# Decoder layer on 8 cores: new instruction orders for TensorE, VectorE, ScalarE and GpSimd

**Profile.** How to read it: one execution, slowest core, us unless ns; L and a number is a source line. 1 busy time by engine, 2 the same in 40 slices (tenths; PEclk the granted TensorE clock), 3 DMA queues, 4 the chain that set the end, 5 groups by cost and what they waited for, 6 DMA issues and landing times.

```text
span 180.4 us, 4015 instructions; the slowest of 8 cores (177.5 to 180.4 us)
## 1 busy us (share of the span) xinstructions
PE 165.2 (92%) x1378; PEld 134.9 (75%) x1378; DVE 134.1 (74%) x355; ACT 117.5 (65%) x301; POOL 99.5 (55%) x139
## 2 busy tenths in 40 slices
PE   7769678999999898989999999999898999999992
PEld 6658566667877766847789788878685888898891
DVE  1589846988887989898596478877879967475563
ACT  2667654976874576556677967676654467787860
POOL 4535513596099588604357466568723455465752
PEclk9999988999999999999999999999999999999998
DMA  5733953344623006000000000000000100000001
GB/s 138 201 146 91 194 198 104 87 115 110 245 50 81 25 5 241 24 4 2 4 2 0 0 0 4 2 0 4 0 0 2 58 0 4 0 0 2 0 4 60
DMA packets 8700, 9.95 MB, mean 55 GB/s; under 512 B 784, under 2 KB 8016, under 8 KB 8272
## 3 DMA queue, kind: packets, MB, share of 16 engines
q1 hardware_dynamic: 7312, 8.68, 16.8%
q10 hardware_dynamic: 1368, 1.02, 2.0%
HBM read 5.99 MB, written 0.52 MB: 36 GB/s over the span
## 4 chain that ended last, share of the span: by engine, by line
PE 63%; DVE 14%; DMA 6%; POOL 5%; ACT 5%; issue 3%; SPq 1%; ACTq 1%; POOLq 0%; DVEq 0%
PE pY L1079 12%; PE pV L974 5%; DMA stacks<-split 4%; PE pS L931 4%; PE pV L1079 3%; PE pH L1053 3%; PE pT L960 3%; PE pX L854 3%; PE pH L1055 3%; PE pH L1054 3%; PE pU L1053 3%; PE pU L1055 3%; PE pU L1054 3%; DMA xl<-x_dram 3%; DVE mx L712 2%
## 5 line engine op out<-in xcount | busy, mean ns | idle before, releaser
L505 POOL TENSOR_TENSOR xw<-qr,xw 128x512 f32<-128x512 f32 x17 | 22.0, 1292 | 16.7 <-ACT qr L628 8.8
L505 POOL TENSOR_TENSOR xw<-kr,xw 128x512 f32<-128x512 f32 x16 | 20.5, 1284 | 18.4 <-ACT kr L628 15.9
L1079 PE MATMUL pY<-w_d,xn1T 128*128 128x128 f32 x212 | 28.4, 276 | 0.8 <-ACT kr L630 0.8
L1079 PEld LDWEIGHTS pY<-w_d,xn1T 128*128 128x128 f32 x212 | 27.0, 191 | 2.8 <-issue 1.4
L712 DVE TENSOR_REDUCE mx<-pS 128x4 f32<-128x512 f32 x32 | 21.9, 685 | 8.4 <-PE pS L931 8.4
L824 DVE SCALAR_TENSOR_TENSOR th<-th,pH 128x512 f32<-128x512 f32 x27 | 18.4, 683 | 12.5 <-ACT th L605 12.2
L560 ACT ACTIVATE PT<-pT 128x512 f32<-128x512 f32 x32 | 19.1, 596 | 8.5 <-PE pT L960 8.3
L605 ACT ACTIVATE th<-pH 128x512 f32<-128x512 f32 x27 | 16.4, 609 | 10.4 <-PE pH L1055 10.4
L628 ACT ACTIVATE qr<-pY,comb 128x128 f32<-128x128 f32 x60 | 17.2, 374 | 5.9 <-PE pY L1079 5.9
L830 DVE SCALAR_TENSOR_TENSOR xn1T<-th,pU 128x512 f32<-128x512 f32 x27 | 18.5, 687 | 2.6 <-PE pY L1079 1.7
L960 PE MATMUL pT<-stacks 120*128 120x128 bf16 x128 | 15.1, 220 | 1.0 <-ACT PT L560 1.0
(11 more groups left out here) (210 smaller groups left out, 424.3 us busy)
## 6 DMA issues: line engine op xcount, KB each, us to landing
stacks<-split SPq DMA_DIRECT2D x20, 128.0 KB
gate_raw<-gate_dram SPq DMA_DIRECT2D x1, 1152.0 KB, 8.8
up_raw<-up_dram SPq DMA_DIRECT2D x1, 1152.0 KB, 7.9
w_d<-down_dram SPq DMA_DIRECT2D x1, 1152.0 KB, 5.8
xl<-x_dram SPq DMA_DIRECT2D x4, 128.0 KB, 4.8
stacks<-split ACTq DMA_DIRECT2D x4, 128.0 KB
ctxs<-ctxT_dram SPq DMA_DIRECT2D x1, 480.0 KB, 5.4
stacks<-bias_rows_dram SPq DMA_DIRECT2D x3, 128.0 KB
```

Of the source, the lines that this page charges most:

```text
L505: pool.tensor_tensor(so_far, yw[i % 2], so_far, ALU.add).then_inc(s.acc_ok, 1)
L1079: last = pe.matmul(bank[:, q * SEQ:(q + 1) * SEQ], gb[:, i % 2, q * SEQ:(q + 1) * SEQ], w_d[:, e, :], start=True, stop=True)
```

**Starting point.**

| what | value |
|---|---|
| time before, median of 3 runs | 182.34 us (182.22 to 182.61) |
| the profiled execution's own time | 182.23 us |
| its span on the slowest core, core 3 | 180.4 us (cores: 177.5 to 180.4) |
| TensorE matmul busy | 165.2 us (92%) |
| VectorE busy | 134.1 us (74%) |
| ScalarE busy | 117.5 us (65%) |
| GpSimd busy | 99.5 us (55%) |
| chain that ended last | PE 63%, DVE 14%, DMA 6%, POOL 5%, ACT 5% |

**Reference program.**

```python
x = x + attn(layernorm(x))          # 16 heads of 8, rope on q and k, position bias, causal softmax, out_w, out_b
x = x + xattn(layernorm(x), ctx)    # one head over 120 context rows, masked by length, W, b
x = x + ffn(layernorm(x))           # router picks 4 of 16 experts (2 of 4 groups), silu(h) * u, plus 2 shared experts
# x: (64, 128, 128) float32, ctx: (64, 120, 128)
```

**Patch.** Four of the five lists are replaced by lists of the same steps in another order, with the same step on the same engine. The 28 `KW` matmuls ahead of `S.0` stay 28. SyncE's list, and so the order of its DMAs, and all code that the steps run are as they were. Below is the beginning of each list, old and new; the lists go on to the last experts.

```diff
--- before.py
+++ after.py
@@ -75,45 +75,42 @@
 TENSOR_ORDER = steps("""
-    KW.3 A1.0 KW.8 AK.0 A1.1 AQ.0 AV.0 AQ.1 A1.2 KW.7 VW.0 AV.1 AK.1 KW.3 AQ.2 AK.2 A1.3 KW.7 S.0 KW.5 S.1 KW.4 AV.2 S.2 AQ.3 S.3 S.4 M.0 VW.1 S.5
-    T.0 AK.3 T.1 V.0 S.6 KW.2 T.2 KW.1 S.7 V.1 T.3 S.8 M.1 V.2 V.3 S.9 T.4 C1.0 S.10 T.5 V.4 S.11 C2.0 T.6 S.12 V.5 C3.0 M.2 T.7 S.13 KW.1 KW.2 V.6
-    V.7 KW.2 S.14 T.8 C1.1 C4.0 S.15 T.9 C2.1 C5.0 V.8 S.16 T.10 C3.1 M.3 V.9 S.17 T.11 V.10 S.18 T.12 C4.1 V.11 C6.0 S.19 KW.1 T.13 KW.1 C5.1 S.20
-    V.12 C7.0 T.14 S.21 V.13 KW.1 KW.1 T.15 S.22 C6.1 C1.2 V.14 V.15 C7.1 S.23 C2.2 M.4 C1.3 AV.3 C3.2 C2.3 C3.3 KW.3 M.5 S.24 KW.8 T.16 S.25 KW.1
...
+    A1.0 AK.0 AQ.0 KW.3 A1.1 KW.8 KW.7 AK.1 AQ.1 KW.3 AV.0 A1.2 VW.0 AV.1 AQ.2 KW.7 AK.2 S.0 A1.3 S.1 AQ.3 S.2 S.3 KW.5 S.4 M.0 AV.2 S.5 T.0 VW.1 T.1
+    S.6 KW.4 V.0 V.1 S.7 T.2 S.8 AK.3 M.1 S.9 T.3 KW.2 V.2 S.10 V.3 T.4 S.11 C1.0 T.5 V.4 S.12 T.6 KW.1 M.2 S.13 V.5 C2.0 T.7 S.14 V.6 C3.0 V.7 T.8
+    S.15 C1.1 T.9 M.3 S.16 V.8 C2.1 T.10 S.17 C3.1 V.9 T.11 S.18 KW.1 KW.2 V.10 T.12 KW.2 V.11 C4.0 S.19 T.13 C5.0 C4.1 V.12 S.20 T.14 C5.1 C6.0 V.13
+    S.21 KW.1 T.15 C6.1 C7.0 KW.1 S.22 V.14 C1.2 C7.1 V.15 M.4 AV.3 S.23 C1.3 C2.2 C2.3 C3.2 S.24 C3.3 M.5 T.16 KW.1 KW.1 KW.3 T.17 V.16 S.25 C4.2
...
 """)
 
 VECTOR_ORDER = steps("""
-    A0.0 A0.1 N1.0 FL.2 FL.3 N1.1 A0.2 AK.0 AQ.0 A3.0 N1.2 A4.0 A0.3 AQ.1 FL.6 N1.3 AK.1 AQ.2 AK.2 A3.1 S.0 FL.7 S.1 S.2 S.3 A4.1
-    A3.2 S.4 M.0 AQ.3 S.5 AK.3 S.6 FL.10 S.7 A4.2 S.8 M.1 S.9 FL.11 S.10 C1.0 S.11 S.12 C3.0 S.13 M.2 N2.0 S.14 C1.1 S.15 A3.3
-    C5.0 S.16 C3.1 S.17 M.3 N2.1 S.18 S.19 A4.3 C5.1 S.20 S.21 C7.0 S.22 C1.2 C7.1 S.23 C1.3 M.4 N3.0 C3.2 N3.1 C3.3 S.24 N2.2 N2.3
...
+    A0.0 FL.2 N1.0 FL.3 FL.6 A0.1 AK.0 N1.1 AQ.0 A3.0 A0.2 FL.7 A4.0 AK.1 N1.2 A0.3 AQ.1 FL.10 N1.3 A3.1 FL.11 AQ.2 S.0 S.1 S.2 AK.2 S.3 A4.1 A3.2
+    S.4 M.0 AQ.3 S.5 S.6 S.7 A4.2 S.8 S.9 M.1 S.10 AK.3 S.11 C1.0 S.12 S.13 M.2 S.14 C3.0 S.15 A3.3 C1.1 S.16 S.17 M.3 C3.1 N2.0 S.18 N2.1 S.19 C5.0
+    A4.3 S.20 C5.1 S.21 C7.0 C7.1 S.22 M.4 C1.2 C1.3 S.23 N3.0 C3.2 N3.1 C3.3 M.5 S.24 N2.2 N2.3 S.25 C5.2 C5.3 S.26 S.27 C7.2 C7.3 S.28 N3.2 N3.3
...
 """)
 
 SCALAR_ORDER = steps("""
-    FL.0 A1.0 FL.1 A1.1 AV.0 B3.0 A3.0 B4.0 ST.0 A4.0 A1.2 ST.3 FL.4 VW.0 A3.1 AV.1 B3.1 FL.5 A3.2 ST.6 A1.3 B4.1 B3.2 A4.1 ST.9 FL.8
-    M.0 FL.9 T.0 VW.1 T.1 A4.2 B4.2 T.2 W.0 T.3 M.1 A3.3 U.0 T.4 T.5 B3.3 C2.0 T.6 W.1 T.7 M.2 U.1 T.8 C4.0 A4.3 T.9
-    C2.1 W.2 T.10 M.3 P2.0 T.11 B4.3 T.12 C4.1 C6.0 U.2 T.13 AV.2 P2.1 T.14 T.15 C6.1 U.3 M.4 C2.2 C2.3 MD.4 W.3 M.5 W.4 AV.3
...
+    FL.0 A1.0 FL.1 FL.4 B3.0 A3.0 B4.0 A1.1 A4.0 ST.0 ST.3 AV.0 B3.1 A1.2 FL.5 AV.1 FL.8 A1.3 B4.1 A3.1 A3.2 ST.6 A4.1 A4.2 ST.9 B3.2 B4.2 M.0 VW.0
+    W.0 T.0 W.1 T.1 VW.1 W.2 T.2 FL.9 M.1 T.3 U.0 T.4 B3.3 T.5 AV.2 T.6 C2.0 M.2 T.7 A3.3 U.1 T.8 T.9 M.3 B4.3 C2.1 T.10 T.11 A4.3 T.12 C4.0 U.2 T.13
+    C4.1 P2.0 T.14 P2.1 C6.0 W.3 C6.1 T.15 W.4 U.3 M.4 MD.4 C2.2 C2.3 W.5 M.5 T.16 AV.3 T.17 C4.2 C4.3 T.18 P2.2 P2.3 C6.2 C6.3 MD.5 T.19 U.4 T.20
...
 """)
 
 POOL_ORDER = steps("""
-    MS.0 A0.0 XK.0 A0.1 A0.2 A3.0 A4.0 A0.3 A3.1 MK.0 A4.1 M.0 A3.2 MK.1 MK.2 MK.3 MK.4 M.1 MK.5 W.0 A4.2 A3.3 M.2 XB.0 XB.1 N2.0
-    M.3 N2.1 C6.0 XW.0 W.1 XW.1 W.2 C6.1 A4.3 M.4 N3.0 XB.2 N3.1 M.5 N2.2 N2.3 XW.2 XW.3 W.3 C6.2 C6.3 M.6 N3.2 N3.3 W.4 W.5
...
+    A0.0 A0.1 MS.0 A3.0 A0.2 A4.0 MK.0 XK.0 A0.3 A3.1 A3.2 A4.1 M.0 A4.2 XB.0 W.0 MK.1 MK.2 M.1 M.2 W.1 W.2 A3.3 XW.0 M.3 XB.1 XB.2 MK.3 N2.0 N2.1
+    XW.1 A4.3 MK.4 C6.0 C6.1 M.4 W.3 W.4 N3.0 N3.1 M.5 XW.2 N2.2 N2.3 W.5 C6.2 C6.3 XW.3 N3.2 N3.3 M.6 M.7 F.0 N2.4 F.1 N2.5 F.2 XW.4 MK.5 XW.5 F.3
...
 """)
```

More of the change, by code:

```diff
@@ L82 @@
[L82 to L85, removed]
@@ L86 @@
-    E.21 F.19 E.22 F.20 E.23 E.24 F.21 F.22 E.25 F.23 E.26 E.27 F.24 F.25 E.28 F.26 E.29 F.27 F.28 E.30 E.31 F.29 F.30 E.32 F.31 E.33 E.34 F.32 F.33
-    E.35 F.34 F.35
+    A1.0 AK.0 AQ.0 KW.3 A1.1 KW.8 KW.7 AK.1 AQ.1 KW.3 AV.0 A1.2 VW.0 AV.1 AQ.2 KW.7 AK.2 S.0 A1.3 S.1 AQ.3 S.2 S.3 KW.5 S.4 M.0 AV.2 S.5 T.0 VW.1 T.1
+    S.6 KW.4 V.0 V.1 S.7 T.2 S.8 AK.3 M.1 S.9 T.3 KW.2 V.2 S.10 V.3 T.4 S.11 C1.0 T.5 V.4 S.12 T.6 KW.1 M.2 S.13 V.5 C2.0 T.7 S.14 V.6 C3.0 V.7 T.8
+    S.15 C1.1 T.9 M.3 S.16 V.8 C2.1 T.10 S.17 C3.1 V.9 T.11 S.18 KW.1 KW.2 V.10 T.12 KW.2 V.11 C4.0 S.19 T.13 C5.0 C4.1 V.12 S.20 T.14 C5.1 C6.0 V.13
@@ new lines @@
+    S.21 KW.1 T.15 C6.1 C7.0 KW.1 S.22 V.14 C1.2 C7.1 V.15 M.4 AV.3 S.23 C1.3 C2.2 C2.3 C3.2 S.24 C3.3 M.5 T.16 KW.1 KW.1 KW.3 T.17 V.16 S.25 C4.2
+    C4.3 T.18 C5.2 C5.3 S.26 KW.8 C6.2 S.27 C6.3 V.17 C7.2 C7.3 T.19 KW.1 S.28 KW.2 KW.1 KW.7 KW.1 V.18 V.19 S.29 T.20 L3.0 S.30 M.6 C1.4 T.21 R.0
+    S.31 E.0 V.20 V.21 T.22 T.23 E.1 V.22 V.23 C2.4 F.0 T.24 M.7 C1.5 E.2 C2.5 T.25 C3.4 F.1 V.24 T.26 C3.5 V.25 V.26 T.27 E.3 F.2 T.28 E.4 F.3 V.27
+    E.5 C4.4 C4.5 F.4 C5.4 C5.5 V.28 T.29 E.6 T.30 V.29 F.5 C6.4 E.7 F.6 T.31 C7.4 E.8 F.7 C6.5 V.30 E.9 F.8 V.31 C7.5 C1.6 E.10 F.9 C1.7 E.11 C2.6
@@ L88 @@
+    C2.7 F.10 C3.6 C3.7 E.12 F.11 E.13 C4.6 C4.7 F.12 C5.6 C5.7 E.14 C6.6 F.13 C6.7 C7.6 C7.7 E.15 F.14 E.16 F.15 L3.1 E.17 R.1 F.16 E.18 E.19 E.20
+    F.17 F.18 F.19 E.21 F.20 E.22 E.23 F.21 E.24 F.22 E.25 F.23 F.24 E.26 E.27 F.25 E.28 F.26 E.29 F.27 F.28 E.30 E.31 F.29 E.32 F.30 E.33 F.31 F.32
+    E.34 F.33 E.35 F.34 F.35
 """)
 VECTOR_ORDER = steps("""
-    A0.0 A0.1 N1.0 FL.2 FL.3 N1.1 A0.2 AK.0 AQ.0 A3.0 N1.2 A4.0 A0.3 AQ.1 FL.6 N1.3 AK.1 AQ.2 AK.2 A3.1 S.0 FL.7 S.1 S.2 S.3 A4.1
-    A3.2 S.4 M.0 AQ.3 S.5 AK.3 S.6 FL.10 S.7 A4.2 S.8 M.1 S.9 FL.11 S.10 C1.0 S.11 S.12 C3.0 S.13 M.2 N2.0 S.14 C1.1 S.15 A3.3
@@ L93 @@
-    C5.0 S.16 C3.1 S.17 M.3 N2.1 S.18 S.19 A4.3 C5.1 S.20 S.21 C7.0 S.22 C1.2 C7.1 S.23 C1.3 M.4 N3.0 C3.2 N3.1 C3.3 S.24 N2.2 N2.3
-    M.5 S.25 C5.2 C5.3 S.26 S.27 C7.2 C7.3 S.28 N3.2 N3.3 S.29 S.30 C1.4 M.6 L3.0 S.31 K0.0 K1.0 E.0 K2.0 E.1 C1.5 M.7 K3.0 E.2
-    C3.4 E.3 N2.4 C3.5 E.4 N2.5 E.5 E.6 C5.4 C5.5 E.7 E.8 C7.4 C7.5 E.9 N3.4 N3.5 E.10 C1.6 C1.7 E.11 C3.6 C3.7 E.12 N2.6 N2.7
-    E.13 C5.6 C5.7 E.14 C7.6 C7.7 E.15 N3.6 N3.7 E.16 L3.1 E.17 K0.1 K1.1 E.18 K2.1 E.19 E.20 K3.1 E.21 E.22 E.23 E.24 E.25 E.26 E.27
@@ L97 @@
-    E.28 E.29 E.30 E.31 E.32 E.33 E.34 E.35 F.34 F.35 G.35
+    A0.0 FL.2 N1.0 FL.3 FL.6 A0.1 AK.0 N1.1 AQ.0 A3.0 A0.2 FL.7 A4.0 AK.1 N1.2 A0.3 AQ.1 FL.10 N1.3 A3.1 FL.11 AQ.2 S.0 S.1 S.2 AK.2 S.3 A4.1 A3.2
+    S.4 M.0 AQ.3 S.5 S.6 S.7 A4.2 S.8 S.9 M.1 S.10 AK.3 S.11 C1.0 S.12 S.13 M.2 S.14 C3.0 S.15 A3.3 C1.1 S.16 S.17 M.3 C3.1 N2.0 S.18 N2.1 S.19 C5.0
+    A4.3 S.20 C5.1 S.21 C7.0 C7.1 S.22 M.4 C1.2 C1.3 S.23 N3.0 C3.2 N3.1 C3.3 M.5 S.24 N2.2 N2.3 S.25 C5.2 C5.3 S.26 S.27 C7.2 C7.3 S.28 N3.2 N3.3
@@ L98 @@
+    S.29 S.30 L3.0 C1.4 M.6 K0.0 K1.0 E.0 S.31 K2.0 E.1 M.7 C1.5 K3.0 E.2 C3.4 E.3 C3.5 E.4 N2.4 N2.5 E.5 C5.4 C5.5 E.6 E.7 E.8 C7.4 E.9 C1.6 C7.5
+    E.10 C1.7 N3.4 N3.5 E.11 C3.6 C3.7 E.12 N2.6 N2.7 E.13 C5.6 C5.7 E.14 C7.6 C7.7 E.15 N3.6 N3.7 E.16 L3.1 E.17 K0.1 K1.1 E.18 K2.1 E.19 E.20 K3.1
+    E.21 E.22 E.23 E.24 E.25 E.26 E.27 E.28 E.29 E.30 E.31 E.32 E.33 E.34 E.35 F.34 F.35 G.35
 """)
 SCALAR_ORDER = steps("""
-    FL.0 A1.0 FL.1 A1.1 AV.0 B3.0 A3.0 B4.0 ST.0 A4.0 A1.2 ST.3 FL.4 VW.0 A3.1 AV.1 B3.1 FL.5 A3.2 ST.6 A1.3 B4.1 B3.2 A4.1 ST.9 FL.8
@@ L102 @@
-    M.0 FL.9 T.0 VW.1 T.1 A4.2 B4.2 T.2 W.0 T.3 M.1 A3.3 U.0 T.4 T.5 B3.3 C2.0 T.6 W.1 T.7 M.2 U.1 T.8 C4.0 A4.3 T.9
-    C2.1 W.2 T.10 M.3 P2.0 T.11 B4.3 T.12 C4.1 C6.0 U.2 T.13 AV.2 P2.1 T.14 T.15 C6.1 U.3 M.4 C2.2 C2.3 MD.4 W.3 M.5 W.4 AV.3
-    T.16 C4.2 C4.3 T.17 P2.2 P2.3 C6.2 MD.5 C6.3 T.18 T.19 W.5 T.20 U.4 L3.0 M.6 T.21 R.0 MD.6 T.22 E.0 T.23 E.1 T.24 U.5 M.7
-    F.0 C2.4 T.25 E.2 MD.7 T.26 C2.5 T.27 F.1 E.3 T.28 F.2 E.4 U.6 F.3 E.5 C4.4 T.29 F.4 E.6 C4.5 F.5 E.7 P2.4 P2.5 T.30
-    F.6 E.8 C6.4 C6.5 F.7 T.31 E.9 F.8 E.10 U.7 F.9 E.11 C2.6 C2.7 F.10 E.12 F.11 E.13 C4.6 C4.7 F.12 E.14 P2.6 P2.7 C6.6 C6.7
@@ L107 @@
-    F.13 E.15 F.14 E.16 L3.1 F.15 E.17 R.1 E.18 F.16 E.19 E.20 F.17 F.18 E.21 E.22 F.19 F.20 E.23 E.24 F.21 F.22 E.25 E.26 F.23 F.24
-    E.27 F.25 E.28 F.26 E.29 F.27 F.28 E.30 E.31 F.29 E.32 F.30 F.31 E.33 E.34 F.32 F.33 E.35 G.33 G.34
+    FL.0 A1.0 FL.1 FL.4 B3.0 A3.0 B4.0 A1.1 A4.0 ST.0 ST.3 AV.0 B3.1 A1.2 FL.5 AV.1 FL.8 A1.3 B4.1 A3.1 A3.2 ST.6 A4.1 A4.2 ST.9 B3.2 B4.2 M.0 VW.0
+    W.0 T.0 W.1 T.1 VW.1 W.2 T.2 FL.9 M.1 T.3 U.0 T.4 B3.3 T.5 AV.2 T.6 C2.0 M.2 T.7 A3.3 U.1 T.8 T.9 M.3 B4.3 C2.1 T.10 T.11 A4.3 T.12 C4.0 U.2 T.13
@@ new lines @@
+    C4.1 P2.0 T.14 P2.1 C6.0 W.3 C6.1 T.15 W.4 U.3 M.4 MD.4 C2.2 C2.3 W.5 M.5 T.16 AV.3 T.17 C4.2 C4.3 T.18 P2.2 P2.3 C6.2 C6.3 MD.5 T.19 U.4 T.20
+    L3.0 M.6 R.0 MD.6 T.21 E.0 T.22 T.23 E.1 U.5 F.0 T.24 M.7 E.2 C2.4 C2.5 T.25 MD.7 T.26 F.1 E.3 T.27 F.2 E.4 T.28 F.3 U.6 E.5 C4.4 C4.5 F.4 T.29
+    E.6 P2.4 P2.5 T.30 F.5 E.7 C6.4 F.6 E.8 T.31 F.7 C6.5 E.9 F.8 E.10 U.7 F.9 E.11 C2.6 C2.7 F.10 E.12 F.11 E.13 C4.6 C4.7 F.12 P2.6 E.14 P2.7 C6.6
+    C6.7 F.13 E.15 F.14 E.16 L3.1 E.17 F.15 R.1 E.18 F.16 E.19 E.20 F.17 F.18 E.21 E.22 F.19 E.23 F.20 F.21 E.24 F.22 E.25 F.23 E.26 F.24 E.27 E.28
@@ L109 @@
```

(10 more changed lines are left out.)

**Outcome.** New time over old: 1.0168, so slower.

The kernel after takes 184.56 us (median of 4 runs, 184.10 to 186.22) against 182.30 us before (4 runs, 182.22 to 182.61): ratio 1.0168, 95% interval 1.0108 to 1.0229. It is slower, where 180.6 was forecast.

What follows compares the result with a forecast made beforehand. The prediction took TensorE to bound the kernel once the first scores start, with the loss before that. From 182.34 us it took 1.3 for the earlier landing and 0.4 for clock, giving 180.6 us, range 178.6 to 182.9.

Steps and rivals of the forecast that it cites:

- The later lists hold the same work on a full TensorE, and I give them nothing: Reordered steps after the scores begin: same work on a TensorE that is hardly idle, so no gain or loss, size nothing.
- The landing comes 1.3 us earlier: Ahead of the first scores: VectorE's first normalise runs sooner, bringing the last stack DMA's landing forward, worth 1.3 us.
- Some of the clock loss goes too: Slow cores after the wait for the stacks: earlier landing recovers a quarter of 1.6 us clock loss, 0.4 us.
- The way out that was named: Ahead of the scores: ScalarE's fills delay the transposed copy, TensorE waits longer, clock falls, 183.4 us; chance of slower 0.22.

**Why the prediction was wrong.**

**The main cause.** The change is slower because its GpSimd list puts a 1.83 us subtraction (W.5) directly behind the step that releases VectorE's normalise N2.3. The subtraction starts first, and the normalise ends only when it does: two normalises lasted 2.07 us instead of 0.73, and TensorE stood for 1.4 us. This makes 1.35 of the 2.1 us that a core at full clock loses from the first score step to the end. With one 0.48 us addition moved between them, the stage from score step 17 to the first expert step was 26.9 us on all eight cores instead of 28.2, and the excess over before was 1.1 us instead of 2.3 by the medians (ratio 1.0080, 1.0037 to 1.0124, instead of 1.0168, 1.0108 to 1.0229; the intervals overlap a little, the stage times do not). With the same collision put into the kernel before, that stage rose from 26.6 to 28.0 us and the time from 181.75 to 183.73 us. The Trainium skill, "SBUF — State Buffer", section "Who interferes with whom", states that VectorE and GpSimd share one pair of ports as an exclusive lock, that a `tensor_scalar` in a 2-port mode needs it while `tensor_reduce` on this chip does not, and that whoever issues first keeps it for the whole instruction. The traces agree: the normalise, a TENSOR_SCALAR, was held until GpSimd ended, and a TENSOR_REDUCE beside the same subtraction took its usual 0.68 us. That this normalise ran in such a mode is inferred from its being held; no trace shows the mode itself.

**"The later lists hold the same work on a full TensorE, and I give them nothing."** This step failed, and it is the one that turned the sign. The same work in another order took 1.9 us more from the first score step to the first expert step at full clock (52.5 against 50.7), and 0.2 more after it. TensorE's 92% busy had been read as if new waits could not reach it. The steps are a chain across four engines, and a wait grown on one link goes through to the end: with the same collision put into the kernel before, TensorE's wait grew by 1.3 us, the stage by 1.35 us, and the last stage stayed at 104.6 us.

**What is left of the 1.9 us.** The new order also has 12 filler matmuls from the first score step to step 17, where the old has 17, and puts the other five behind step 17: TensorE's waits for row maxima grew from 1.1 to 2.5 us on core 0, and the fillers were done later on top. With the addition moved and these five put into the waits of the first scores, first scores to first expert step took 50.8 us, and the time was 181.99 us against 181.75 (ratio 1.0025, interval 0.9996 to 1.0054). That accounts for all but 0.2 us of the 1.9; counted to the end of the kernel, 0.4 of 2.1 us is left, and its cause was not followed.

**"The landing comes 1.3 us earlier."** The landing is that of the last DMA into the stacks that the first scores read. The mechanism held up to the DMA queue. The first normalise came 1.3 us earlier on the slowest core, and the last of the four DMAs was issued by 16.18 us instead of 17.45 on the mean of the cores, 1.3 us earlier. The first scores then started at 22.52 us on the mean instead of 23.02, on the slowest core at 23.10 instead of 23.53. So the term was worth 0.4 to 0.5 us: the earlier issue did not bring as early a landing. On the two cores that had not waited for the landing before, the scores started 0.5 and 0.6 us later. What held the transfers back was not tried. The slowest core's DMA engines were busy without a break from 20 to 23 us in both kernels (a share of 1.09 before, 1.04 after), and the load of the gate weights right behind them in the same queue, issued 1.3 us earlier too, took 10.2 us instead of 8.8, so it landed no earlier.

**"Some of the clock loss goes too", 0.4 us.** It went the other way. TensorE reached the scores sooner and waited for them 1.5 us on the mean of the cores instead of 1.2. In the profiled runs, four cores lost 1.3 to 2.4 us to a lower clock between first scores and first expert step, where two had lost 1.2 to 1.6 before. On the slowest core that is 0.8 us more. But with twelve fillers in that wait the kernel took 187.62 us against 184.35 of before, a ratio of 1.0157: two cores lost clock at the scores all the same, and three behind step 17, right after the wait for the held normalise. The collision goes with clock losses of its own: in the four profiled kernels that have it, 8 of 32 cores took 1.2 to 2.7 us more than the others from step 17 to the first expert step, and in before and the two kernels with the addition moved, none of 24 did (26.5 to 26.9 us on each). Which of the cores loses the clock stays open.

**The way out that was named.** The forecast named a landing that hardly moves and a clock that falls on more cores, for 183.4 us, as the strongest way to a slower kernel. Its reason was that ScalarE's two fills in a row would hold up the second quarter's transposed copy. That copy came 2.1 us later (12.71 us instead of 10.64), but the DMAs of the first quarter were issued 1.3 us earlier all the same. The first scores started 0.4 to 0.5 us earlier and the clock fell on more cores, which makes 0.8 of the 2.5 us between the slowest cores. With the old order up to score step 17 and only the rest new, the scores ran as before (24.0 us to step 17) and the kernel was still slower, 185.75 us against 184.35 (ratio 1.0062, 1.0039 to 1.0085).

**What to carry to other kernels.**

When two orders hold the same operations, compare them stage by stage on cores at full clock; whole times mix in the clock, and here differed by 2 us between runs of one kernel. Look at what GpSimd starts right behind the step that releases a short VectorE operation on SBUF: a long GpSimd operation there became part of the chain (1.4 us), with a short one between them the normalise took 0.47 us instead of 0.34, and VectorE operations that read PSUM were not held (0.68 and 0.28 us). A wait of 1.4 us can also be followed by a lower clock, so it can cost more than itself. A seam between two valid orders is an order of its own, and can cost more than either: here 191.51 us, where the old order took 184.35 beside it and the new one costs some 2.3 us.

**What the runs showed of the hardware that was not expected.**

A 0.34 us normalise on VectorE lasted 1.82 us beside a 1.81 us subtraction on GpSimd, and the subtraction lost nothing. Issuing four 128 KB stack DMAs 1.3 us earlier brought the first scores forward by only 0.5 us on the mean. Filling a wait of 0.6 to 2.3 us ahead of the scores with matmuls did not keep the clock: core 2 held 1.00 to 66 us and, after a wait of 1.4 us for the held normalise, ran at 0.64 from 66 to 68 us.
